# A two-layer graph and expert program on eight cores: expert shares spread by 128-row products, moments of few tiles by the aggregate instruction, the second half's weight product moved into the first expert's blocks

## The chip, the cores and the metric

The program runs on the 8 cores of one Trainium2 chip, each computing 512 of the 4096 rows; a core receives all inputs it needs, rotated so that its own rows come first, and there is no exchange between cores. The time is that of the slowest core, in microseconds (us) on the device. Engines: PE is TensorE (PEld its weight loads), DVE is VectorE, ACT is ScalarE, POOL is GpSimd, SP issues the transfers.

## What is computed

Four layers in a row, each added to its input; N = 4096, D = 128. `_layernorm` has no learned scale.

```python
x = x + L0_gnn(layernorm(x), x2, adj, ...)   # (adj @ x1), (adj @ x2), x (2 + eps), 3 relu layers each, merged by Wm
x = x + L0_ffn(layernorm(x), ...)            # router weight per row; the top N/2 - 1 rows get gelu(x w1) w2 times their weight
x = x + L1_gnn(layernorm(x), adj, W, B)      # weights = where(adj < 1, exp(-2 (1/adj - 1)**2), 0); weights @ (x W + B)
x = x + L1_ffn(layernorm(x), ...)            # E = 8 experts, hidden 512, top 2 per row:
#   gate = x Wg.T + bg; p = softmax(top 2)
#   out += combine[:, e] * (relu(x W1[e].T + b1[e]) W2[e].T + b2[e])   for e in 0..7
```

Every core computes the first two layers for all rows (the third needs them all) and the third and fourth for its own 512.

## The kernel before, in words

Each engine's program is written by hand in order; engines are tied by semaphores (`wait_ge`, `then_inc`). Products with float32 accuracy are made of three passes over high and low parts (`split3`, lines 1212 to 1214).

**First pass.** For each of 8 chunks of 512 rows (NC = 8), 16 units of the adjacency are loaded, split by ACT (`ahi`, L559) and DVE (`alo`, L814) and multiplied. The graph layers, the merge and the residual of a chunk run between the units of the next one. `residual(c)` on DVE adds the merged bank and takes the statistics of four tiles (`bn_stats`, L847). For chunks 1 to 7 `stats_of` makes the moments with `bn_aggr` (L853) and POOL the rsqrt. The last, `residual(NC)`, is followed on DVE itself by `moments(CT)` (CT = 4 tiles), `rsqrt_start` and three Newton rounds (L777 to L786), `norm` (L857) and the router's weights (`router`, L872).

**The feed-forward layer and the search.** PE runs `ffn_up` and `ffn_down` of the 8 chunks. In the same stretch DVE searches the limit of the top rows, four bits at a time: it makes 15 counts of a row (L1040, L1041, L1004), PE sums them over the rows by a small product (`count(n)`, L1337 and L1335), DVE takes a digit of the sums (L1044 to L1046). Count n stands at a fixed place of PE's order, every fourth block (COUNT_FROM, COUNT_STEP), so PE stands still there if DVE isn't ready. POOL meanwhile makes the low parts of the next chunk's input (`zp_low`, L467) and sums rows (`with_ffn`, L476). ACT evacuates, scales and turns. Then DVE finishes the choice (`select`, L1090), ACT norms (L692), and PE does the neighbour products (`neighbours`, L1389) for its 512 rows, in two halves of 256 (`HALF`). POOL's `place_ones` writes the pattern of ones that ACT copies to `pick` (L697), which stands in ACT's order ahead of `sum_out`.

**Third layer's end, per half h.** `sum_out(h)` on ACT evacuates the gathered sum (L701), `weighted(h)` on PE multiplies it by the weights (L1403) onto the residual in bank 6, DVE's `stats` and `rsqrt` norm two tiles (L807, `moments`, L777 to L786, L1121), `normed_turn(h)` on PE turns them (L1410), ACT and DVE make high and low parts (L706, L1124). PE's order around it is:

```python
            half_up(0, 0)
            weighted(1)
            half_up(1, 0)
            half_down(0, 0)
            half_down(1, 0, range(0, 2))
            normed_turn(1)
            half_down(1, 0, range(2, HB))
            half_up(0, 1)
```

`half_up(e, h)` is expert e's first product for half h in HB = 4 blocks, `half_down` its second; ACT makes the hidden rows and their high parts for half 0 (`first_half`, L714, L716), POOL the low parts (L521). Then come the gate product (L1508), the choice of two experts on DVE (`choose`, `combine_weights`) and the transposes of the combine weights (L1515).

**Experts.** From there on PE does per expert a share, `expert_up` and `expert_down`, 24 products of 512 columns and the share. `expert_share(e)` (L1483) spreads row e of the combine weights, high and low part, over all 128 partitions: `pick[:, e, :]`, 16 rows with ones in rows e and E + e, times `cTs`, 16 rows x 512. DVE makes three of four hidden blocks (L1135), the last block's low part (`last_low`, L1143) and the sums (L1181, L1185), ACT the high parts, POOL three low parts (L531). The result is summed in bank 6 (L1534) and stored.

Of the kernel before, what the change touches and what calls it, by code (L numbers as in the profile page):

```python
# [23 lines left out]
def build_program(nc, adj_tiles, x_in, x2_in, wpack_in, rows_in, moe_w1_in, moe_w2_in, sens_dram, parts_dram, out, cols, first_cols, rows):  # L24
# [3 lines left out]
    f32, f32r, bf16 = mybir.dt.float32, mybir.dt.float32r, mybir.dt.bfloat16  # L28
    i32, u32 = mybir.dt.int32, mybir.dt.uint32
    ALU = mybir.AluOpType  # L30
# [42 lines left out]
    with ctx:  # L73
        def sb(name, shape, dt=f32):
            return ctx.enter_context(nc.sbuf_tensor(name, shape, dt))

        def sem(name):
            return ctx.enter_context(nc.semaphore(name))

        def under(name, shape):  # L80

            with ExitStack() as early:
                return early.enter_context(nc.sbuf_tensor(name, shape, f32r))
# [11 lines left out]
        mparts = under("mparts", [P, 4, CW])  # L95
        pick = under("pick", [2 * E, E, P])
        hT = sb("hT", [P, HB, CW])
# [101 lines left out]
        zlo = sb("zlo", [P, CW], f32r)  # L199
        cTs = sb("cTs", [2 * E, CW], f32r)  # L200
        w2hi = sb("w2hi", [P, E, HB, D], f32r)
# [76 lines left out]
        gate_done, diff_ready, exp_ready, comb_ready = sem("gate_done"), sem("diff_ready"), sem("exp_ready"), sem("comb_ready")  # L278
        cT_done, cT_ready, cb_done, cb_ready = sem("cT_done"), sem("cT_ready"), sem("cb_done"), sem("cb_ready")
        up2_done, hhi_ready, hfull_ready, hlo_ready = sem("up2_done"), sem("hhi_ready"), sem("hfull_ready"), sem("hlo_ready")  # L280
# [111 lines left out]
        def _(pool):  # L392
# [112 lines left out]
            def place_ones():  # L505

                pool.wait_ge(xa_used, T)
                for half, buf in enumerate((outt, x3)):
                    own.link(pool.memset(buf[0:2 * E, :, :], 0.0))
                    own.link(pool.affine_select(out=buf[0:2 * E, :, :], in_=buf[0:2 * E, :, :], compare_op=ALU.not_equal, fill=1.0,  # L510
                                                base=-half * E // 2, pattern=[[-1, E // 2], [0, P]], channel_multiplier=1))
                    pool.affine_select(out=buf[0:2 * E, :, :], in_=buf[0:2 * E, :, :], compare_op=ALU.not_equal, fill=1.0,
                                       base=-E - half * E // 2, pattern=[[-1, E // 2], [0, P]], channel_multiplier=1).then_inc(ones_placed, 1)
# [21 lines left out]
        def _(act):  # L535
# [159 lines left out]
            for half, buf in enumerate((outt, x3)):  # L695
                act.wait_ge(ones_placed, half + 1)
                act.activation(pick[:, half * E // 2:(half + 1) * E // 2, :], buf[0:2 * E, :, :], ACT.Copy).then_inc(pick_ready, 1)  # L697

# [60 lines left out]
            act.wait_ge(cT_done, 1)  # L759
            act.activation(cTs[:, :], bank[7][0:2 * E, :], ACT.Copy).then_inc(cT_ready, 1)  # L760
            for e in range(E):
# [10 lines left out]
        def _(dve):  # L772
# [20 lines left out]
            def moments(n, bn=bn6, a=0):  # L793
# [9 lines left out]
                                                  op0=ALU.mult, op1=ALU.add))  # L803

            def stats(src, n):
                for k in range(n):
                    own.do(dve.bn_stats(bn6[:, k, :], src(k)))  # L807
                own.wait()
                moments(n)

# [172 lines left out]
            own.wait()  # L983
            moments(CT)
            rsqrt_start(mv[:, 0:CT, 1], CT)
# [223 lines left out]
        def _(pe):  # L1209
# [229 lines left out]

            def half_up(e, h):  # L1440
                pe.wait_ge(w1_in[e // EG], 32)
                pe.wait_ge(zlo_ready, h + 1)
                for k in range(HB):

# [51 lines left out]


            half_up(0, 0)
            weighted(1)
            half_up(1, 0)  # L1500
            half_down(0, 0)
# [106 lines left out]
```

## Time and profile before

| | |
|---|---|
| median of 3 runs | 586.46 us (586.19, 586.46, 601.64) |
| the profiled execution's own time | 588.12 us |
| its span, slowest core (core 1) | 586.4 us, mean granted clock 0.985 |
| spans of cores 0, 2 to 7 | 580.8, 580.8, 579.1, 581.3, 579.7, 580.1, 580.2 us |
| busy share of the span on core 1 | PE 94%, PEld 75%, DVE 72%, ACT 60%, POOL 30% |
| chain that ended last | PE 68%, DVE 14%, DMA 6%, ACT 5%, POOL 3% |

The profiled execution's time has 1.7 us around its span. Core 1 is 5.1 to 7.3 us longer than the others, all of it before 430 us. A row of a timeline reads: start in us, length in us, engine, line, operation, result<-inputs, their shapes, how many; in brackets the idle time of the engine before it and who ended that. Where several are merged (x8) the length runs from the first's start to the last's end. PE's products overlap, so their pace is the distance of the starts and not the length. The granted clock is a share of 2.4 GHz.

### The profile page before, as it was taken

The numbers are of one execution on the slowest core, as the hardware profiler recorded it, in microseconds if no ns is written. First come the engines' busy times: TensorE is split into PE (matmuls) and PEld (weight loads), VectorE is DVE, ScalarE is ACT, GpSimd is POOL, SyncE is SP. The second block draws the span as 40 slices with busy tenths as digits, with TensorE's granted clock in tenths as the row PEclk, the third lists the DMA queues.
The fourth block names the chain that finished last, engine by engine and source line by source line (L and its number), as shares of the span: only waits on it lengthen the run. The fifth ranks groups of instructions, "written<-read, shape, count | busy, mean of one in ns | idle before, by whom it ended". The sixth has DMA issues, their size and how long they took to land.

```text
span 586.4 us, 7137 instructions; the slowest of 8 cores (579.1 to 586.4 us)
## 1 busy us (share of the span) xinstructions
PE 553.1 (94%) x2461; PEld 439.7 (75%) x2461; DVE 422.4 (72%) x803; ACT 349.8 (60%) x513; POOL 175.5 (30%) x170
## 2 busy tenths in 40 slices
PE   2698989999999999899999999999998999998997
PEld 2477868887888888688888888888764666887775
DVE  4474778669868866786896686565659688847886
ACT  4767476648658655665775654464254667646653
POOL 4777933104004000400300140030212322214683
PEclk9989999999999999799999999999999999998999
DMA  8985889998898989959887878573079402900000
GB/s 244 321 232 193 246 262 253 295 280 252 253 280 277 242 264 279 226 164 294 305 250 205 307 234 261 193 227 142 2 216 312 190 1 90 327 15 1 2 1 18
DMA packets 36868, 119.53 MB, mean 204 GB/s; under 512 B 3936, under 2 KB 4704, under 8 KB 36704
## 3 DMA queue, kind: packets, MB, share of 16 engines
q1 hardware_dynamic: 36832, 119.08, 66.5%
q8 instruction: 19, 0.31, 0.2%
q14 instruction: 17, 0.14, 0.1%
HBM read 102.03 MB, written 17.04 MB: 203 GB/s over the span
## 4 chain that ended last, share of the span: by engine, by line
PE 68%; DVE 14%; DMA 6%; ACT 5%; POOL 3%; issue 2%; SPq 1%; ACTq 0%; POOLq 0%; DVEq 0%
PE bank L1212 20%; PE bank L1213 19%; PE bank L1214 19%; DMA raw<-adj_tiles_dram 6%; DVE alo L814 3%; PE bank L1257 2%; ACT ahi L559 2%; PE bank L1290 2%; PE bank L1389 2%; ACT hT L549 2%; DVE XU L1090 1%; DVE mparts L901 1%; PE bank L1247 1%; DVE rs_t L785 1%; POOL rs_y L417 1%
## 5 line engine op out<-in xcount | busy, mean ns | idle before, releaser
L814 DVE TENSOR_TENSOR alo<-raw,ahi 128x1024 fp32r<-128x1024 f32 x128 | 169.9, 1332 | 109.1 <-ACT ahi L559 108.7
L1212 PE MATMUL bank<-ahi,xhi 128*128 128x512 f32 x512 | 204.9, 400 | 16.7 <-DVE alo L814 16.7
L559 ACT ACTIVATE ahi<-raw 128x1024 fp32r<-128x1024 f32 x128 | 134.8, 1057 | 134.6 <-PE bank L1214 98.2
L1213 PE MATMUL bank<-alo,xhi 128*128 128x512 f32 x512 | 202.1, 395 | 0.0
L1214 PE MATMUL bank<-ahi,xlo 128*128 128x512 f32 x512 | 201.3, 393 | 0.0
L1212 PEld LDWEIGHTS bank<-ahi,xhi 128*128 128x128 f32 x512 | 97.7, 191 | 39.8 <-DVE alo L814 18.3
L1214 PEld LDWEIGHTS bank<-ahi,xlo 128*128 128x128 f32 x512 | 97.7, 191 | 21.1
L1213 PEld LDWEIGHTS bank<-alo,xhi 128*128 128x128 f32 x512 | 97.7, 191 | 20.9 <-issue 0.7
L484 POOL TENSOR_TENSOR phi<-stage,cp 128x512 fp32r<-128x512 f32 x16 | 21.1, 1321 | 134.7 <-DMA stage<-moe_w_dram 134.7
L460 POOL TENSOR_SCALAR rs_v<-mv 128x4 f32<-128x4 f32 x7 | 3.4, 481 | 144.7 <-DVE mv L853 144.7
L531 POOL TENSOR_TENSOR hlo<-hfull,hhi 128x512 fp32r<-128x512 f32 (+1 forms) x24 | 31.5, 1340 | 16.1 <-ACT hhi L732 16.0
L486 POOL TENSOR_TENSOR plo<-stage,phi 128x512 fp32r<-128x512 f32 x16 | 29.5, 1846 | 1.3
L1389 PE MATMUL bank<-wt,VM 128*128 128x256 f32 x128 | 28.6, 380 | 1.1 <-ACT VM L692 1.0
L1290 PE MATMUL bank<-hT,wp 128*128 128x512 f32 x64 | 29.5, 599 | 0.0
L628 ACT ACTIVATE ms<-bank,wp 128x512 f32<-128x512 f32 x42 | 27.6, 673 | 1.9 <-PE bank L1214 1.9
L901 DVE TENSOR_TENSOR mparts<-ms,mparts 128x512 fp32r<-128x512 f32 x28 | 28.0, 1038 | 0.0
L1389 PEld LDWEIGHTS bank<-wt,VM 128*128 128x128 f32 x128 | 23.9, 190 | 5.1 <-issue 2.1
L467 POOL TENSOR_TENSOR zp<-zT,zp 128x512 fp32r<-128x512 f32 x8 | 10.4, 1297 | 46.3 <-ACT zp L586 46.3
L1212 PE MATMUL bank<-mparts,gparts 128*128 128x512 f32 x42 | 17.7, 422 | 5.8 <-DVE mparts L901 5.8
L595 ACT ACTIVATE hT<-bank,wp 128x512 f32<-128x512 f32 x32 | 19.9, 711 | 3.5 <-PE bank L1214 3.5
L831 DVE SCALAR_TENSOR_TENSOR sens<-sens 128x1024 f32<-128x1024 f32 x16 | 19.5, 1219 | 3.3 <-DMA sens<-adj_tiles_dram 3.3
L837 DVE SCALAR_TENSOR_TENSOR sens<-sens 128x1024 f32<-128x1024 f32 x16 | 20.6, 1286 | 0.0
(232 smaller groups left out, 809.0 us busy)
## 6 DMA issues: line engine op xcount, KB each, us to landing
raw<-adj_tiles_dram SPq DMA_DIRECT2D x128, 512.0 KB, 6.2
sens<-adj_tiles_dram SPq DMA_DIRECT2D x16, 512.0 KB, 9.1
sens_dram<-sens SPq DMA_DIRECT2D x16, 512.0 KB, 6.7
wt<-sens_dram SPq DMA_DIRECT2D x8, 1024.0 KB, 11.1
stage<-moe_w_dram SPq DMA_DIRECT2D x16, 256.0 KB, 10.1
parts_dram<-phi SPq DMA_DIRECT2D x16, 256.0 KB, 5.1
parts_dram<-plo SPq DMA_DIRECT2D x16, 256.0 KB, 6.5
w1hi<-parts_dram SPq DMA_DIRECT2D x4, 512.0 KB, 21.2
```

The costliest lines, as they stand in the source:

```text
L484: pool.tensor_tensor(hi, src, zero, ALU.add).then_inc(whi_ready, 1)
L486: pool.tensor_tensor(lo, src, hi.bitcast(f32), ALU.subtract).then_inc(wlo_ready, 1)
L531: pool.tensor_tensor(hlo[e % 2][:, k, h], hfull[e % 2][:, k, h], hhi[e % 2][:, k, h].bitcast(f32), ALU.subtract).then_inc(hlo_ready, 1)
L559: act.activation(ahi[n % R1][:, :], raw[n % A1][:, :], ACT.Copy).then_inc(hi_ready, 1)
L628: act.activation(ms[:, b, :], bank[2 + b][:, :], ACT.Relu, bias=wp[:, a:a + 1]).then_inc(m_ready, 1)
L814: dve.tensor_tensor(alo[n % R1][:, :], raw[n % A1][:, :], ahi[n % R1][:, :].bitcast(f32), ALU.subtract).then_inc(lo_ready, 1)
L901: dve.tensor_tensor(mlo[b], ms[:, b, :], mhi[b].bitcast(f32), ALU.subtract).then_inc(mlo_ready, 1)
L1212: pe.matmul(dst, whi, mhi, start=start, stop=False)
L1213: pe.matmul(dst, whi, mlo, start=False, stop=False)
L1214: return pe.matmul(dst, wlo, mhi, start=False, stop=stop)
L1290: pe.matmul(down_bank(f)[:, :], wp1[:, a:a + D], hidden(f)[:, k, :], start=k == 0, stop=k == HB - 1).then_inc(down_done, 1)
L1389: last = pe.matmul(bank[(2, 0)[h]][:, HALF[h]], VM[:, i * CT + t, :], wt[i][:, t, HALF[h]], start=i == 0 and t == 0, stop=i == NC - 1 and ...
```

## The change

Three edits, made together.

1. `pick` gets 128 rows instead of 16, and so does `cTs`. POOL clears `cTs` first (`cT_cleared`) and fills the ones over 128 rows; rows 16 and up stay zero. ACT copies 128 rows of the pattern, and writes rows 0 to 15 of `cTs` as before. The share product then contracts over 128 rows.
2. `few_moments(n)` takes the place of `moments(n)` in `stats` (two tiles, twice) and after `residual(NC)` (four tiles): one `bn_aggr` for each tile and one wait, for six operations over all tiles with their waits.
3. `weighted(1)` stands after the first two of the four blocks of `half_up(0, 0)`.

```diff
-        pick = under("pick", [2 * E, E, P])
+        pick = under("pick", [P, E, P])
...
-        cTs = sb("cTs", [2 * E, CW], f32r)
+        cTs = sb("cTs", [P, CW], f32r)
...
             def place_ones():
 
+                pool.memset(cTs[:, :].bitcast(f32), 0.0).then_inc(cT_cleared, 1)
                 pool.wait_ge(xa_used, T)
                 for half, buf in enumerate((outt, x3)):
-                    own.link(pool.memset(buf[0:2 * E, :, :], 0.0))
-                    own.link(pool.affine_select(out=buf[0:2 * E, :, :], in_=buf[0:2 * E, :, :], compare_op=ALU.not_equal, fill=1.0,
+                    own.link(pool.memset(buf[:, :, :], 0.0))
+                    own.link(pool.affine_select(out=buf[:, :, :], in_=buf[:, :, :], compare_op=ALU.not_equal, fill=1.0,
...
-                act.activation(pick[:, half * E // 2:(half + 1) * E // 2, :], buf[0:2 * E, :, :], ACT.Copy).then_inc(pick_ready, 1)
+                act.activation(pick[:, half * E // 2:(half + 1) * E // 2, :], buf[:, :, :], ACT.Copy).then_inc(pick_ready, 1)
...
-            act.activation(cTs[:, :], bank[7][0:2 * E, :], ACT.Copy).then_inc(cT_ready, 1)
+            act.wait_ge(cT_cleared, 1)
+            act.activation(cTs[0:2 * E, :], bank[7][0:2 * E, :], ACT.Copy).then_inc(cT_ready, 1)
...
+            def few_moments(n):
+                for k in range(n):
+                    own.do(dve.bn_aggr(mv[:, k, :], bn6[:, k, :]))
+                own.wait()
+
             def stats(src, n):
                 for k in range(n):
                     own.do(dve.bn_stats(bn6[:, k, :], src(k)))
                 own.wait()
-                moments(n)
+                few_moments(n)
...
             own.wait()
-            moments(CT)
+            few_moments(CT)
             rsqrt_start(mv[:, 0:CT, 1], CT)
...
-            def half_up(e, h):
+            def half_up(e, h, blocks=range(HB)):
...
-                for k in range(HB):
+                for k in blocks:
...
-            half_up(0, 0)
+            half_up(0, 0, range(0, 2))
             weighted(1)
+            half_up(0, 0, range(2, HB))
```

The lines of the changed file are 1 to 8 higher than those of the file before. On DVE, after the last residual (`bn` are the statistics, `mv` mean and variance, `rs_v` the rsqrt's input), before:

```order
L847 BN_STATS bn<-x 128x6 x4
L796 TENSOR_TENSOR mv<-bn 128x4
L797 TENSOR_TENSOR rs_t<-bn 128x4
L798 TENSOR_TENSOR rs_y<-bn 128x4
L799 TENSOR_SCALAR mv<-mv 128x4
L800 SCALAR_TENSOR_TENSOR rs_y<-rs_y 128x4
L802 SCALAR_TENSOR_TENSOR mv<-rs_t,rs_y 128x4
L777 TENSOR_SCALAR rs_v<-mv 128x4
```

and in the changed program, at the same place of DVE's order:

```order
L854 BN_STATS bn<-x 128x6 x4
L809 BN_AGGR mv<-bn 128x2 x4
L779 TENSOR_SCALAR rs_v<-mv 128x4
L780 TENSOR_SCALAR rs_t<-rs_v 128x4
L781 TENSOR_SCALAR rs_y<-rs_t 128x4
```

Six operations became one for each of the four tiles; what follows is the same. At the two halves' statistics it is two aggregates for six operations.

On PE, at the start of the first expert (`zhi`, `zlo` with `w1hi`, `w1lo` are its blocks, three products each; `hT` with `wp` is the weight product of the second half), before, from the second block on:

```order
L1212 MATMUL bank<-zhi,w1hi 128x256
L1213 MATMUL bank<-zlo,w1hi 128x256
L1214 MATMUL bank<-zhi,w1lo 128x256
L1212 MATMUL bank<-zhi,w1hi 128x256
L1213 MATMUL bank<-zlo,w1hi 128x256
L1214 MATMUL bank<-zhi,w1lo 128x256
L1212 MATMUL bank<-zhi,w1hi 128x256
L1213 MATMUL bank<-zlo,w1hi 128x256
L1214 MATMUL bank<-zhi,w1lo 128x256
L1403 MATMUL bank<-wp,hT 128x128 x2
```

and changed, likewise from the second block on:

```order
L1219 MATMUL bank<-zhi,w1hi 128x256
L1220 MATMUL bank<-zlo,w1hi 128x256
L1221 MATMUL bank<-zhi,w1lo 128x256
L1410 MATMUL bank<-wp,hT 128x128 x2
L1219 MATMUL bank<-zhi,w1hi 128x256
L1220 MATMUL bank<-zlo,w1hi 128x256
L1221 MATMUL bank<-zhi,w1lo 128x256
```

The weight product moved ahead of two blocks, six products; nothing else on PE changed its place.

On POOL, `place_ones` (`outt` and `x`, which is x3, hold the pattern), before:

```order
L476 TENSOR_TENSOR x<-XU,VM 128x512
L509 MEMSET outt 16x512
L510 AFFINE_SELECT outt<-outt 16x512
L512 AFFINE_SELECT outt<-outt 16x512
L509 MEMSET x 16x512
L510 AFFINE_SELECT x<-x 16x512
L512 AFFINE_SELECT x<-x 16x512
```

and changed:

```order
L476 TENSOR_TENSOR x<-XU,VM 128x512
L507 MEMSET cTs 128x512
L510 MEMSET outt 128x512
L511 AFFINE_SELECT outt<-outt 128x512
L513 AFFINE_SELECT outt<-outt 128x512
L510 MEMSET x 128x512
L511 AFFINE_SELECT x<-x 128x512
L513 AFFINE_SELECT x<-x 128x512
```

One operation was added, ahead of POOL's wait for DVE's last statistics, and six have 128 rows.

## Rows read from the trace of the kernel before

**Rows 1.** PE at the first two counts of the search, timeline
```profile
448.03 0.18 PE L1337 MATMUL bank<-cnt,ones 128*128 128x15 bf16 x1 [1.01 <-DVE cnt L1004]
...
452.95 0.18 PE L1337 MATMUL bank<-cnt,ones 128*128 128x15 bf16 x1 [1.36 <-DVE cnt L1004]
```

**Rows 2.** DVE, timeline, from the moments of the last residual to count 1
```profile
437.18 1.31 DVE L796 TENSOR_TENSOR mv<-bn 128x4 f32<-128x4 f32 x1
...
439.14 0.17 DVE L777 TENSOR_SCALAR rs_v<-mv 128x4 f32<-128x4 f32 x1
...
449.08 1.18 DVE L1046 SCALAR_TENSOR_TENSOR Thi<-digit,Thi 128x1 f32<-128x1 f32 x1
450.29 1.22 DVE L1040 TENSOR_SCALAR thr<-steps,Thi 128x15 f32<-128x15 f32 x1
```

**Rows 3.** POOL, timeline, of the same stretch
```profile
437.17 1.30 POOL L467 TENSOR_TENSOR zp<-zT,zp 128x512 fp32r<-128x512 f32 x1 [7.14 <-ACT zp L586]
...
448.95 1.29 POOL L467 TENSOR_TENSOR zp<-zT,zp 128x512 fp32r<-128x512 f32 x1 [7.18 <-ACT zp L586]
```

**Rows 4.** aggregates on DVE and POOL beside them, timeline, early on
```profile
35.66 0.65 DVE L823 BATCH_NORM_AGGREGATE mv<-bn 128x2 f32<-128x6 f32 x8
...
34.59 1.67 POOL L417 TENSOR_TENSOR rs_y<-rs_v,mhalf 128x8 f32<-128x8 f32 x1
```

**Rows 5.** POOL, then DVE, timeline, the statistics of the second half
```profile
524.84 6.43 POOL L521 TENSOR_TENSOR hlo<-hfull,hhi 128x256 fp32r<-128x256 f32 x8 [16.30 <-ACT hhi L716]
...
525.36 0.50 DVE L807 BATCH_NORM_STATS2 bn<-bank 128x6 f32<-128x128 f32 x2 [2.77 <-PE bank L1403]
...
532.11 0.73 DVE L1121 TENSOR_SCALAR z<-bank,mv,rs_y 128x128 f32<-128x128 f32 x2
```

**Rows 6.** PE, timeline, from the turn of the first half to the gate product
```profile
521.33 0.38 PE L1410 MATMUL bank<-ident,z 128*128 128x128 f32 x2
...
523.09 0.47 PE L1212 MATMUL bank<-zhi,w1hi 128*128 128x256 f32 x1
...
524.71 0.60 PE L1403 MATMUL bank<-wp,hT 128*128 128x128 f32 x4
...
532.57 0.79 PE L1410 MATMUL bank<-ident,z 128*128 128x128 f32 x2 [2.24 <-DVE z L1121]
...
534.45 0.45 PE L1212 MATMUL bank<-zhi,w1hi 128*128 128x256 f32 x1
...
536.69 0.95 PE L1508 MATMUL bank<-wp,zT 128*128 128x8 f32 x8
```

**Rows 7.** core 1 by stretch: length, busy (x) by engine, PEclk, DMA share, GB/s
```profile
436.00:453.50 17.50, 15.13 (x59) 9.30 (x58) 16.20 (x50) 10.15 (x20) 5.12 (x4) 1.00 0.99 300
...
533.00:537.00 4.00, 4.00 (x23) 4.00 (x23) 1.85 (x4) 1.60 (x4) 0.63 (x1) 0.59 0.00 0
...
544.00:581.00 37.00, 36.89 (x157) 27.52 (x158) 31.78 (x40) 23.31 (x39) 27.27 (x18) 1.00 0.00 1
```

**Rows 8.** PE, timeline, around the share product of expert 1
```profile
549.09 0.39 PE L1214 MATMUL bank<-zhi,w1lo 128*128 128x512 f32 x1
549.41 0.50 PE L1483 MATMUL bank<-cTs,pick 16*128 16x512 f32 x1
...
550.17 0.39 PE L1213 MATMUL bank<-hlo,w2hi 128*128 128x512 f32 x1
```

**Rows 9.** DVE, timeline, the last low part of expert 2
```profile
550.24 1.49 DVE L1143 TENSOR_TENSOR hlo<-hfull,hhi 128x512 fp32r<-128x512 f32 x1
```

**Rows 10.** PEld, timeline, the last products of the program
```profile
580.86 0.97 PEld L1534 LDWEIGHTS bank<-ident,acc 128*128 128x128 f32 x8 [0.46 <-DVE acc L1185]
```

**Rows 11.** POOL and ACT, timeline: last select, early select, copy to pick
```profile
507.92 0.62 POOL L512 TENSOR_SCALAR_AFFINE_SELECT x<-x 16x512 f32<-16x512 f32 x1
...
1.85 0.29 POOL L403 TENSOR_SCALAR_AFFINE_SELECT ident<-ident 128x128 f32<-128x128 f32 x1 [0.15 <-POOL iota8i L401]
...
513.09 0.61 ACT L697 ACTIVATE pick<-outt 16x512 fp32r<-16x512 f32 x1
```

More of the change, by code:

```diff
@@ L278, in build_program @@
         gate_done, diff_ready, exp_ready, comb_ready = sem("gate_done"), sem("diff_ready"), sem("exp_ready"), sem("comb_ready")
-        cT_done, cT_ready, cb_done, cb_ready = sem("cT_done"), sem("cT_ready"), sem("cb_done"), sem("cb_ready")
+        cT_cleared, cT_done, cT_ready, cb_done, cb_ready = sem("cT_cleared"), sem("cT_done"), sem("cT_ready"), sem("cb_done"), sem("cb_ready")
         up2_done, hhi_ready, hfull_ready, hlo_ready = sem("up2_done"), sem("hhi_ready"), sem("hfull_ready"), sem("hlo_ready")
@@ L505, in place_ones @@
             def place_ones():
+                pool.memset(cTs[:, :].bitcast(f32), 0.0).then_inc(cT_cleared, 1)
                 pool.wait_ge(xa_used, T)
                 for half, buf in enumerate((outt, x3)):
-                    own.link(pool.memset(buf[0:2 * E, :, :], 0.0))
-                    own.link(pool.affine_select(out=buf[0:2 * E, :, :], in_=buf[0:2 * E, :, :], compare_op=ALU.not_equal, fill=1.0,
+                    own.link(pool.memset(buf[:, :, :], 0.0))
+                    own.link(pool.affine_select(out=buf[:, :, :], in_=buf[:, :, :], compare_op=ALU.not_equal, fill=1.0,
                                                 base=-half * E // 2, pattern=[[-1, E // 2], [0, P]], channel_multiplier=1))
-                    pool.affine_select(out=buf[0:2 * E, :, :], in_=buf[0:2 * E, :, :], compare_op=ALU.not_equal, fill=1.0,
+                    pool.affine_select(out=buf[:, :, :], in_=buf[:, :, :], compare_op=ALU.not_equal, fill=1.0,
                                        base=-E - half * E // 2, pattern=[[-1, E // 2], [0, P]], channel_multiplier=1).then_inc(ones_placed, 1)
```

## The prediction

> **What bounds the kernel now.** I read the spans of the cores first (the table of times): core 1 ends last at 586.4 us and the other seven between 579.1 and 581.3, so whatever makes core 1 late lies ahead of the change, and the tail that the change touches runs alike on all eight. The busy shares and the chain of waits say PE (94% busy, the table again), but an average over the span says little of the tail. So I went through the timelines by engine, from the end of the first pass on, looking only for places where PE stands still or is slow. There are four. At the two first counts of the router's search PE waits 1.01 and 1.36 us for DVE [rows 1]. At the turn of the second half's normed rows it waits 2.24 us for DVE, and after that the granted clock is 0.59 on average over four microseconds, between its levels of 1.2 and 2.4 GHz [rows 6, 7]. In the expert loop it never idles, but each product that spreads a share is surrounded by slow spacing [rows 8]. The fourth, a wait for the combine weights ahead of their transposes, is not touched. Each edit answers one of the first three.
>
> **Moments by the aggregate, at the count.** The old moments of residual 8 are six small DVE operations with three waits. The first began at 437.18 and took 1.31 us, since POOL's subtraction ran from 437.17 to 438.47; the rsqrt began at 439.14 [rows 2, 3]. Four aggregates take its place. Eight of them took 0.65 us while a POOL operation of two inputs ran beside them (35.66 in 34.59 to 36.26), so I price four at 0.38 us and don't let POOL hold them up [rows 4]. They end at about 437.6; the next small operation, the rsqrt's first, then runs into the same POOL subtraction and ends with it at 438.5. Its successor starts at 438.5, where before it was 439.14 + 0.20 = 439.34: DVE is 0.8 us ahead. (Were the aggregates held like the old first operation, to 438.5, the gain would be 439.14 - 438.8 = 0.3.)
> The Trainium skill, page "SBUF — State Buffer", section "Who interferes with whom", says that a DVE instruction contends with GpSimd only if it has two SBUF inputs or runs in a mode with two ports; the aggregate has one input of 6 elements, so by this rule the 0.8 stands, and the trace agrees (0.65 us for eight beside POOL).
>
> What is late next: PE had waited 1.01 us at count 0, so 0.2 is left. At count 1 the lead grows. DVE's two operations at 449.08 and 450.29 took 1.18 and 1.22 us because POOL's subtraction began at 448.95 and another followed it; ops of this size take 0.17 when free [rows 2, 3]. POOL's start hangs on ACT and PE's earlier turn, not on DVE, so it stays. Moved up by 0.8, DVE's first one starts at 448.3 and the second at 448.5, both ahead of POOL: some 2 us of holding goes, and the answer is there before PE asks. So PE's 1.36 us vanish too [rows 1]. Term a = 0.8 + 1.36 = 2.2 us. Bounds: 0.3 + 0.2 if the lead isn't enough to slip in front of POOL, 2.4 if both waits go wholly. After count 2 PE runs without a gap in both, and what follows is released by PE or DVE, so the lead stays until the neighbour products.
>
> **Moments and the weight product in the second half.** In the first half the same edit is free of effect: PE turns those rows at 521.33, behind 24 neighbour products that it runs anyway, half a microsecond after DVE had them [rows 6]. In the second, the weight product at 524.71 now stands behind two of the four blocks of the first expert: twelve products took 523.09 to 524.71, and two blocks without the slow first one are worth 6 x 0.12 = 0.7 us [rows 6]. The gathered sum that it needs must have left its bank by then: ACT has one short copy ahead of that, so I take it as just there; a miss costs what it misses. The two later blocks come 0.4 us later than now, to about 524.8 and 525.2. They go by way of ACT to POOL, which takes 0.80 us for a block and gets to the third at 526.4 [rows 5], so this costs nothing.
> DVE's chain then runs from 524.6 instead of 525.36. It is held by POOL, whose eight subtractions of 0.80 us (524.84 to 531.27) let through about two small operations each: from 525.36 to the scaling at 532.11 DVE needed 6.75 us [rows 5]. With two aggregates (0.2 us) for six operations, the rsqrt's twelve begin at 525.4; the releases at 525.6, 526.4, 527.2, 528.0, 528.9 and 529.7 pass two each, and the scaling starts at 529.9: 2.2 us earlier. PE's own queue ended at 530.33, so it waits no more there. Then transposes, ACT's copy and DVE's low part follow as before (scaling at 532.11 to the next block at 534.45 is 2.34 us), but the two last low parts of POOL (to 531.27) come first; I get the block at 532.1, 2.35 us earlier [rows 6].
> The clock: its 0.59 follows the 2.24 us of idle PE; the two waits at the counts, 1.01 and 1.36 us, left it at 1.00 [rows 1, 7]. With gaps of at most 0.4 left, I expect 2.4 GHz throughout: twelve products from the block at 534.45 to the gate at 536.69 took 2.24 us, at full clock 12 x 0.12 = 1.44 [rows 6]. That gives the gate product 2.35 + 0.8 = 3.15 us. But then DVE meets POOL's low parts of the second half inside its choice of experts, where before they had just ended: one hold of up to 0.73, I take 0.55. Term b = 2.6 us. Bounds: 1.2 if the clock drops again and holds cost 0.6 more in the chain; 3.2 without the hold.
>
> **Shares with 128 rows.** From the last product before a share (549.09) over the 16-row one (549.41) to the second after it (550.17) PE took 1.08 us, where three spacings of 0.23 are 0.69 [rows 8]: each passage costs 0.39. There are eight shares, the last two adjacent, so seven passages = 2.7 us if 128-row products run like their neighbours. The order of PE's products doesn't change, only their shape.
> The Trainium skill pulls two ways. Page "TensorEngine Tiling (Array Packing)", section "Key Properties", says changing the tiling mode drains the engine; by this the 0.39 goes. Page "TensorE: Matmul & The Clock Gate", section "Why this matters for your kernels", says one product of K=32 takes the time of one of K=128; read alone it makes this edit worth nothing, the first rival below.
> Not all of the 2.7 arrives. Expert 2's last low part is done by DVE at 551.73 [rows 9], and PE wants it eight products after 550.17, at 552.01 [rows 8]; two passages ahead of it bring PE there 0.77 earlier, so PE waits and keeps 0.23. At the end PE's weight load waited 0.46 us for DVE's sum already [rows 10], so the last passage gives about 0.1. Term c = 0.23 + 4 x 0.39 + 0.1 = 1.9 us, between 0 and 2.7. From 544 to 581 DVE is busy 31.8 of 37.0 us and POOL 27.3, part of it in holds [rows 7]; with 2 us less both still fit.
> The cost: POOL fills 128 rows instead of 16 and clears one tile more. A select of 128 rows x 128 took 0.29 us, one of 16 rows x 512 0.62 [rows 11]: the elements of a row set the time, not the rows, so the fill costs what it did, and its end at 508.54 has 4.5 us until ACT copies at 513.09. The added clear (bounds: the 0.29 and the 0.62 of these rows) runs while POOL waits for DVE anyway.
>
> **Sum.** 2.2 + 2.6 + 1.9 = 6.7 us. The profiled execution took 588.12 us (span 586.4), so it would take 581.4; the median is 586.46, and less 6.7 it is **579.8 us**. By the bounds the gain is 1.7 to 8.3, most of it between 3.5 and 8.
>
> **Rivals.**
> 1. The slow spacing isn't the rows' doing (it could be the wait on a semaphore ahead of each share). For: the share's weight load never overlaps, put down to issue. Against: other waits that were long met cost no spacing. Then c = 0: 586.46 - 4.8 = 581.7.
> 2. POOL's lock takes the second-half gain: DVE's chain slips by one subtraction, PE idles over a microsecond, the clock falls again. b is then 1.2 and the time 586.46 - 5.3 = 581.2. For: the chain's eight holds; against: the slots counted above leave 0.2 us.
> 3. Slower: POOL's fills grow with the rows. Six of them at 0.62 and a little between are some 4 us, and ACT's copy of them stands in front of its copy of the gathered sum, so beyond 4 + 4.5 = 8.5 us every further one is on the path. At eight times the time they last 32 us: 24 us late, 586.46 - 6.7 + 24 = 604. Against it stand the two selects [rows 11].
> 4. Core 1's extra 5.6 us isn't there in the new program: 574.2 with the same edits.
>
> **How the numbers follow.** Forecast 0.62; rival 1 0.12, rival 2 0.15, rival 3 0.04, rival 4 0.07. The first three lie between 578 and 583.5; I give 575.8 to 584 as the range. A measurement of this kernel tells about 2%, 11.7 us, from no change. Faster by more needs rival 4 or the top of every bound: 0.07. Slower by more is rival 3: 0.04. Within: 0.89.
>
> **What would show it.** Waits of PE at counts 0 and 1 under 0.3 us; the second half's weight product within 1 us of the first block of expert 0, the scaling within 6 us of it, no idle of PE over 1 us ahead of the turn, and a clock of 1.00 behind it; shares spaced 0.23 on both sides and 5.7 us apart; fills of POOL of 0.5 to 0.7 us each. Wrong if aggregates are held by POOL, if the clock still halves, if shares keep 0.4, or if ACT waits for the fills.

## The result and the profile after

The changed kernel took 580.41 us, median of 5 runs (580.09 to 582.25), where the kernel before took 586.46. The ratio is 0.990, with a 95% interval of 0.988 to 0.992. The forecast was 579.8 us, a change of less than 2%. Some executions of either kernel run some per cent longer, with a lower granted clock on one half of the chip, and the ratios and means given here leave them out.

The spans of the cores come first, because core 1 stood out before.

```profile
core 0: 578.7 us, clock 0.991
core 1: 574.1 us, clock 0.994
...
core 3: 570.9 us, clock 0.994
...
```

Core 1 is now one of the shorter ones and core 0 ends last. What makes one core late lies in the first 430 us, which the change leaves alone: the start of DVE's last residual add differs by 8 us between the cores of one profile, and which core is last changes from profile to profile. A span therefore says little about an edit worth 2 us. Behind that add, however, the eight cores run nearly alike. So I read starts of operations on each core and took medians over the eight. Four starts cut the tail in three stages: DVE's residual add of the last chunk, the first half's weight product, the transposes of the combine weights, and the last group of PE's products (the second eight of the sixteen final sums). These are the numbers of every comparison below; the table has them for every kernel that was run.

| kernel (median of eight cores, us) | add to weight product | to transposes | to last products | sum |
|---|---|---|---|---|
| before | 80.13 | 28.39 | 37.79 | 146.31 |
| changed | 77.84 | 26.28 | 36.18 | 140.30 |
| shares only | 80.15 | 28.39 | 36.18 | 144.72 |
| moments at the count only | 77.78 | 29.82 | 37.78 | 145.38 |
| moments in the statistics only | 80.10 | 27.89 | 37.79 | 145.78 |
| weight product only | 80.10 | 28.03 | 37.79 | 145.92 |
| before, wait filled with products | 80.09 | 27.87 | 37.79 | 145.75 |
| changed, shares of 64 rows | 77.83 | 26.27 | 37.84 | 141.94 |
| changed, shares of 32 rows | 77.83 | 26.27 | 37.87 | 141.97 |
| changed, weight product after one block | 77.82 | 25.83 | 36.18 | 139.83 |
| changed, transposes covered | 77.85 | 26.37 | 36.93 | 141.15 |
| the last two together | 77.83 | 25.92 | 36.93 | 140.68 |
| and share 1's copy ahead | 77.84 | 25.91 | 35.75 | 139.50 |
| changed, once more | 77.88 | 26.27 | 36.18 | 140.33 |

The change gives 2.29 + 2.11 + 1.61 = 6.01 us, and the measured medians differ by 6.05. That these agree so closely is in part luck. In run 11 the spans of all eight cores are on record for every execution of both kernels: averaged, the changed kernel is 6.8 us shorter (0.9 either way), where its stages give 5.98. Run 5 shows a likely source of the rest, the clock.

**The count stage.** DVE's timeline of core 0 (start, duration, line, operation) beside POOL's answers to [rows 2, 3].

```profile
435.43 0.38 DVE L809 BATCH_NORM_AGGREGATE mv<-bn 128x2 f32<-128x6 f32 x4
435.84 0.90 DVE L779 TENSOR_SCALAR rs_v<-mv 128x4 f32<-128x4 f32 x1
...
446.56 0.16 DVE L1053 SCALAR_TENSOR_TENSOR Thi<-digit,Thi 128x1 f32<-128x1 f32 x1
446.75 0.23 DVE L1047 TENSOR_SCALAR thr<-steps,Thi 128x15 f32<-128x15 f32 x1
```

```profile
435.41 1.31 POOL L467 TENSOR_TENSOR zp<-zT,zp 128x512 fp32r<-128x512 f32 x1 [7.14 <-ACT zp L587]
...
447.22 1.63 POOL L467 TENSOR_TENSOR zp<-zT,zp 128x512 fp32r<-128x512 f32 x1 [7.17 <-ACT zp L587]
```

The four aggregates took 0.38 us although POOL's subtraction ran beside all of them; the next small operation was held until it ended (435.41 + 1.31 = 436.72). At count 1 the two operations that had taken 1.2 us each now take 0.16 and 0.23, ahead of POOL at 447.22. PE's two counts, which answer to [rows 1]:

```profile
445.51 0.18 PE L1344 MATMUL bank<-cnt,ones 128*128 128x15 bf16 x1 [0.22 <-DVE cnt L1011]
...
448.90 0.18 PE L1344 MATMUL bank<-cnt,ones 128*128 128x15 bf16 x1
```

0.22 and 0.00 us of waiting where 1.01 and 1.36 were.

**The second half.** DVE's chain from the statistics to the scaling, then POOL beside it, then its PE neighbours, all of core 0, answer to [rows 5, 6].

```profile
520.67 0.50 DVE L814 BATCH_NORM_STATS2 bn<-bank 128x6 f32<-128x128 f32 x2 [2.08 <-PE bank L1410]
521.20 0.25 DVE L809 BATCH_NORM_AGGREGATE mv<-bn 128x2 f32<-128x6 f32 x2
521.48 0.17 DVE L779 TENSOR_SCALAR rs_v<-mv 128x2 f32<-128x2 f32 x1
521.69 0.73 DVE L780 TENSOR_SCALAR rs_t<-rs_v 128x2 int32<-128x2 int32 x1
...
522.66 0.57 DVE L786 SCALAR_TENSOR_TENSOR rs_t<-rs_y 128x2 f32<-128x2 f32 x1
...
526.53 0.73 DVE L1128 TENSOR_SCALAR z<-bank,mv,rs_y 128x128 f32<-128x128 f32 x2
```

```profile
520.85 6.41 POOL L522 TENSOR_TENSOR hlo<-hfull,hhi 128x256 fp32r<-128x256 f32 x8 [16.29 <-ACT hhi L717]
```

```profile
520.00 0.63 PE L1410 MATMUL bank<-wp,hT 128*128 128x128 f32 x4
...
527.00 0.65 PE L1417 MATMUL bank<-ident,z 128*128 128x128 f32 x2 [0.66 <-DVE z L1128]
...
530.12 0.95 PE L1516 MATMUL bank<-wp,zT 128*128 128x8 f32 x8
```

From the weight product to the scaling 6.53 us pass, 0.9 less than before, and the product itself stands 0.7 us earlier. Six operations of the chain are held (0.73, then 0.57 and more), each up to the end of one of POOL's subtractions. PE waits 0.66 us, not 2.24, and the window behind the turn has a clock of 1.00 where [rows 7] had 0.59:

```profile
527.00:531.00 4.00, 3.74 (x29) 3.38 (x29) 1.95 (x5) 2.00 (x6) 0.99 (x3) 1.00 0.00 0
```

**The shares.** PE around share 2, which answers to [rows 8]:

```profile
545.70 0.50 PE L1219 MATMUL bank<-hhi,w2hi 128*128 128x512 f32 x1 [0.37 <-DVE hlo L1150]
...
546.27 0.40 PE L1221 MATMUL bank<-hhi,w2lo 128*128 128x512 f32 x1
546.50 0.39 PE L1490 MATMUL bank<-cTs,pick 128*128 128x512 f32 x1
546.73 0.39 PE L1219 MATMUL bank<-zhi,w1hi 128*128 128x512 f32 x1
...
552.20 0.40 PE L1490 MATMUL bank<-cTs,pick 128*128 128x512 f32 x1
```

0.23 us on either side, 5.70 to the next share. Just ahead stands the wait for expert 2's last low part, 0.37 us. POOL's fills on 128 rows (start, duration) were as quick as those on 16 [rows 11]:

```profile
494.93 0.53 POOL L507 MEMSET cTs<- 128x512 f32 x1
...
501.09 0.64 POOL L511 TENSOR_SCALAR_AFFINE_SELECT outt<-outt 128x512 f32<-128x512 f32 x1
```

### The profile page after: what moved, and what is told of

It is laid out like the page before. It is cut to its first block, busy times and chain, and to the rows that moved or that the text cites. A ratio compares the mean times of both kernels' runs of the same rounds, so it can differ in the third digit from the quotient of the medians.

```text
span 578.7 us, 7130 instructions; the slowest of 8 cores (570.9 to 578.7 us)
## 1 busy us (share of the span) xinstructions
PE 548.6 (95%) x2461; PEld 438.5 (76%) x2461; DVE 420.3 (73%) x793; ACT 349.9 (60%) x513; POOL 174.6 (30%) x171
## 4 chain that ended last, share of the span: by engine, by line
PE 68%; DVE 15%; ACT 5%; POOL 4%; DMA 3%; issue 2%; SPq 0%; ACTq 0%; DVEq 0%; POOLq 0%
PE bank L1219 20%; PE bank L1221 19%; PE bank L1220 19%; DMA raw<-adj_tiles_dram 3%; PE bank L1264 3%; DVE alo L821 2%; PE bank L1297 2%; ACT ahi L560 2%; ACT hT L550 2%; PE bank L1396 2%; DVE XU L1097 1%; DVE mparts L908 1%; POOL rs_y L417 1%; POOL xlo L430 1%; PE bank L1254 1%
## 5 line engine op out<-in xcount | busy, mean ns | idle before, releaser
L484 POOL TENSOR_TENSOR phi<-stage,cp 128x512 fp32r<-128x512 f32 x16 | 22.5, 1403 | 134.7 <-DMA stage<-moe_w_dram 134.7
L486 POOL TENSOR_TENSOR plo<-stage,phi 128x512 fp32r<-128x512 f32 x16 | 26.1, 1632 | 1.3
L550 ACT ACTIVATE hT<-XU,nmr,rs_y 128x128 f32<-128x128 f32 x32 | 13.2, 484 | 12.0 <-POOL nmr L419 12.0
L838 DVE SCALAR_TENSOR_TENSOR sens<-sens 128x1024 f32<-128x1024 f32 x16 | 19.5, 1219 | 0.0
```

Source lines behind the costliest of these rows:

```text
L486: pool.tensor_tensor(lo, src, hi.bitcast(f32), ALU.subtract).then_inc(wlo_ready, 1)
L550: act.activation(hT[:, g % 4, k * D:(k + 1) * D], XU[:, t, :], ACT.Identity, bias=nmr[:, t:t + 1], scale=rs_y[:, t:t + 1]).then_inc(x1n_r, 1)
```

## The experiments

The first four put one part of the change alone into the kernel before. Their ratios to before are given, but their intervals overlap and are about as wide as the effects; the stages decide. In all runs the edit is shown by its main lines.

**1. Shares of 128 rows alone.** `pick`, `cTs` and the fills have 128 rows and `cTs` is cleared; nothing else of the change.

```
-        pick = under("pick", [2 * E, E, P])
+        pick = under("pick", [P, E, P])
```

> The kernel before with the shares of 128 rows alone. Theory (the 16-row product costs 0.39 us per passage): shares spaced 0.23 us from both neighbours, share to share 5.7 instead of 6.1 us, 1.6 to 1.9 us less from the transposes of the combine weights to the end, time 0.3% below before; PE waits of 1.01 and 1.36 us at the counts and 2.24 us at the turn stay. Rival (the wait on a semaphore ahead of the share costs it): spacing stays 0.3 to 0.4, 0.0 us less. Rival (the fills of POOL grow with the rows): ACT's copy of pick waits and the time grows by many us.

Measured: ratio 0.997 (0.994 to 1.000). The first two stages are those of before to 0.02 us, the third is 1.61 shorter, share to share 5.72 against 6.09. All the semaphores ahead of the shares are still there, so the rival that blamed them falls. Both copies of pick are early enough, so the rival of the slow fills falls too.

**2. Aggregates at the count alone.**

```
             residual(NC)
             own.wait()
-            moments(CT)
+            few_moments(CT)
```

> The kernel before with aggregates for the moments of residual 8 alone. Theory (DVE's lead of 0.8 us lets it slip in front of POOL's next subtraction, so it grows to 2.2): PE waits at counts 0 and 1 under 0.3 us each instead of 1.01 and 1.36, 2.2 us less from the count stage to the first weight product, nothing given back later; the turn's wait stays 2.24 us. Rival (aggregates are held by POOL like the old first operation): 0.3 to 0.5 us less. Rival (the search is paced by something later, the lead is given back by count 9): 0 us at the first neighbour product.

Measured: ratio 0.995 (0.993 to 0.997). PE waits 0.21 and 0.00 at the two counts, the first stage is 2.35 us shorter, and the wait at the turn is still 2.25. So far the theory. But I had expected nothing to be given back, and in this profile the second stage is 1.43 us longer than before. The windows of core 1, where before the clock was low for 3.4 us:

```profile
516.00:520.00 4.00, 2.15 (x14) 1.57 (x13) 3.59 (x13) 2.44 (x7) 3.08 (x5) 1.00 0.01 4
522.00:526.00 4.00, 4.00 (x21) 4.00 (x21) 1.78 (x4) 1.97 (x5) 1.54 (x3) 0.50 0.00 0
526.00:530.00 4.00, 4.00 (x19) 4.00 (x20) 2.99 (x19) 2.60 (x6) 0.74 (x2) 0.50 0.00 0
531.00:534.00 3.00, 3.00 (x16) 2.39 (x15) 2.83 (x11) 0.35 (x1) 0.95 (x2) 1.00 0.00 0
```

(After the length, busy time with counts of PE, PEld, DVE, ACT and POOL, then the granted clock.) The clock stayed at 1.2 GHz, its 0.50, for 10.2 us, although PE was busy from the turn on. It did so on four cores; on three more it was low for 6.8 us, and on one for 3.4 as on all eight cores of before. The same wait of PE therefore has a price that differs from core to core. What goes with the price is where the low clock began: on the four cores 0.6 to 0.9 us ahead of the turn, on the three 2.0 to 2.1 us behind it, and wherever it lasted 3.4 us, in before and in runs 1 to 4, between 0.5 ahead and 1.7 behind. What sets that start stays open.

It is not this kernel, however. Over all executions on that chip the mean granted clock was 0.990 for this kernel (96 readings of a core) and 0.990 for before (256 readings), so before meets the dear cases too, and its first profile caught only the cheap one. The mean span of the cores was 2.6 us shorter than before's (0.6 either way), which is the count stage's 2.35 with nothing given back.

**3. Aggregates in the statistics alone** (both halves).

```
                     own.do(dve.bn_stats(bn6[:, k, :], src(k)))
                 own.wait()
-                moments(n)
+                few_moments(n)
```

> The kernel before with aggregates in the statistics of the gathered rows alone (both halves), the weight product where it was. Theory: first half nothing; second half four small operations fewer in a chain that POOL paces with two per 0.8 us, so the scaling 1.2 to 1.6 us earlier, PE's wait ahead of the turn 0.7 to 1.0 us instead of 2.24 and, since 1.36 us left the clock alone, clock 1.00 behind it, worth another 0.8; less one hold in the choice of experts: 1.5 to 2.0 us of the 2.1 that both edits of the second half give together. Rival (each edit simply shortens the chain, the clock has no part): 1.3 us here and 0.8 in the run with the weight product alone, and the same clock row as before in both.

Measured: ratio 0.997 (0.995 to 0.999). From the weight product to the turn 7.06 us on six cores and 6.48 on two, for 7.86; the first half is unchanged (9.00 us from weight product to weight product). PE waits 1.43 to 1.47 us on the six and 0.87 on the two. The clock is the surprise. Two cores of this profile:

```profile
526.92 0.64 PE L1415 MATMUL bank<-ident,z 128*128 128x128 f32 x2 [0.86 <-DVE z L1126]
...
528.00:531.00 3.00, 2.93 (x14) 2.66 (x13) 1.55 (x4) 1.08 (x3) 0.43 (x1) 0.50 0.00 0
```

```profile
529.89 0.65 PE L1415 MATMUL bank<-ident,z 128*128 128x128 f32 x2 [1.46 <-DVE z L1126]
...
530.00:534.00 4.00, 3.74 (x29) 3.39 (x30) 1.85 (x5) 2.10 (x6) 0.83 (x2) 1.00 0.00 0
```

Core 6 waited 0.86 us and its clock fell; core 7 waited 1.46 and kept it. In all it fell on six of the eight. The gain is 0.50 us in the median, not 1.5 to 2.0, and between -0.4 and 1.9 by core. The waits at the counts, of 1.36 us, had left the clock up, and I had taken a wait of that length to be harmless; at the turn it is not.

**4. The weight product behind two blocks alone.**

```
-            half_up(0, 0)
+            half_up(0, 0, range(0, 2))
             weighted(1)
+            half_up(0, 0, range(2, HB))
```

> The kernel before with the second half's weight product behind two of the four blocks of expert 0 alone, the six old operations of the moments kept. Theory: the chain starts 0.76 us earlier and keeps its 6.75 us, PE's wait ahead of the turn is 1.5 us, between the 1.36 that left the clock at 1.00 and the 2.24 that halved it; 0.5 to 0.8 us less if the clock still falls, 1.3 to 1.6 if not. Rival (simple sum): 0.8 us. With the run of the aggregates alone the two should add up to more than the 2.1 us of both together if the clock stays up in both, to less if it falls in both.

Measured: ratio 0.998 (0.996 to 1.000). The product is 0.72 us earlier, but the chain is 0.32 longer (7.72 for 7.40 to the scaling), PE's wait 1.86, the clock fell on seven of eight cores, and 0.36 us arrive at the transposes, less than either range that I gave. Parts 3 and 4 alone make 0.50 + 0.36 = 0.86 us; together they make 2.11. Of the missing 1.25 us, 0.38 is there at the scaling already: measured from the first weight product it comes 1.58 us earlier with both, but 0.81 and 0.39 with one alone, since the holds fall otherwise. The other 0.87 lies behind the scaling, where with both no core's clock fell. The cores whose clock stayed up with one edit alone agree: two in run 3 gained 1.35 and 1.91 us and one in this run 0.92, where the medians are 0.50 and 0.36.

**5. The wait filled.** To part the clock from the chain, the kernel before got 17 products into an idle bank in front of the turn.

```
             half_down(1, 0, range(0, 2))
+            filler(17)
             normed_turn(1)
...
+            def filler(n):
+                for _ in range(n):
+                    pe.matmul(bank[7][:, HALF[0]], w1hi[:, 0, 0:P], zhi[:, HALF[0]], start=True, stop=True)
```

> The kernel before, with 17 products of 256 columns (0.12 us each, 2.0 us) put in front of the second half's turn, that write a bank which nobody reads: PE works through the 2.24 us that it waited, nothing else changes. Theory (the granted clock falls because PE stands still, and the removed wait bought it back): wait of PE at the turn 0.2 us, the turn itself at the same time after the weight product (7.86 us), clock 1.00 behind it on all eight cores, from the turn to the gate product 3.1 us instead of 3.8 to 4.3; transposes of the combine weights 0.6 to 0.8 us earlier. Rival (the clock falls by the load of the program at that place, not by the wait): clock 0.50 for 3.4 us or more as before, no gain, or a loss from the added work. Rival (the fillers hold up something): the turn later than 7.86 us.

Measured: ratio 0.998 (0.995 to 1.001), stages as expected on all eight cores. PE waits 0.23 us; the turn comes 7.89 us after the weight product, 0.03 later than before.

```profile
528.01 0.65 PE L1410 MATMUL bank<-ident,z 128*128 128x128 f32 x2 [0.23 <-DVE z L1121]
...
528.00:532.00 4.00, 3.73 (x29) 3.38 (x29) 1.97 (x5) 1.98 (x6) 0.71 (x2) 1.00 0.00 0
```

The gate product is 0.96 us earlier (11.02 for 11.98 after the weight product), the transposes 0.52, for 0.6 to 0.8 expected. Work that computes nothing made the kernel faster at that stage, because it kept the clock. The rest of the 0.96 goes where the prediction had put a hold: from gate to transposes 7.85 us pass instead of 7.48, and so they do in the changed kernel (7.85). A small operation in the choice of experts shows it, before (core 1) and in this run (core 0):

```profile
538.32 0.19 DVE L1154 TENSOR_TENSOR pd<-top 128x4 f32<-128x4 f32 x1
```

```profile
532.77 0.65 DVE L1154 TENSOR_TENSOR pd<-top 128x4 f32<-128x4 f32 x1
```

Over all executions the mean granted clock was 0.9945 in this run and 0.9901 for before beside it, and the mean span was 1.2 us shorter (0.7 either way). By the two clocks the average execution of before has about 0.0044 x 581 / 0.5 = 5.1 us of low clock that this run has not, an estimate; the first profile of before had 3.4. The 0.52 us is what the clock costs in the cheap case, and the average is probably more.

**6 and 7. Shares of 64 and of 32 rows** in the changed kernel, the other rows being zeros anyway.

```
-                pe.matmul(share_bank(e)[:, :], pick[:, e, :], cTs[:, :], ...
+                pe.matmul(share_bank(e)[:, :], pick[0:64, e, :], cTs[0:64, :], ...
```

> The changed kernel with shares of 64 rows (the first 64 of pick and cTs; the others hold zeros). If any product that doesn't use all 128 rows pays the passage: share to share 6.09 us as before and 1.6 us more at the end. If only small ones do: 5.72 us. If the cost grows with the rows left out: between.

> The changed kernel with shares of 32 rows. If any product that doesn't use all 128 rows pays the passage: share to share 6.09 us, the same as with 64 and with 16. If the cost is that of a row group of 16 or 32 alone: more than with 64 rows. Rival of the prediction (the semaphore): 5.72 us, since the semaphores are those of the changed kernel.

Measured: share to share 6.11 us with both, third stage 37.84 and 37.87. The passage costs the same with 16, 32 and 64 rows. PE with 32:

```profile
546.90 0.39 PE L1221 MATMUL bank<-hhi,w2lo 128*128 128x512 f32 x1
547.22 0.50 PE L1490 MATMUL bank<-cTs,pick 32*128 32x512 f32 x1
547.64 0.50 PE L1219 MATMUL bank<-zhi,w1hi 128*128 128x512 f32 x1
547.98 0.39 PE L1220 MATMUL bank<-zlo,w1hi 128*128 128x512 f32 x1
```

From the product before to the second after it 1.08 us, as in [rows 8] with 16 rows. The Trainium skill, page "TensorEngine Tiling (Array Packing)", section "Key Properties", says that a change of the tiling mode drains the engine; by this rule any of the three smaller shapes pays and 128 rows don't, and the traces agree, at 0.39 us for the way in and out.

**8. The weight product behind one block** instead of two, in the changed kernel.

```
-            half_up(0, 0, range(0, 2))
+            half_up(0, 0, range(0, 1))
             weighted(1)
-            half_up(0, 0, range(2, HB))
+            half_up(0, 0, range(1, HB))
```

> The changed kernel with the second half's weight product behind one of the four blocks of the first expert instead of two. Theory (DVE's chain paces this stage and starts when the weight product ends): ACT's copy of the gathered sum ended at 519.87 and the product would be asked at 519.6, so it starts some 0.1 us earlier than now, not 0.36, unless the copy is early; PE then waits there 0.2 us or so, and the gain is 0.0 to 0.2 us at the turn. Rival (the slots that POOL leaves decide, not the start): the turn at the same time to 0.05 us. Slower if the block moved behind it is late for POOL: POOL gets its second block at 521.6, so 0.36 us later is no loss.

Measured: 0.45 us less in the second stage, more than I gave either theory; the ratio to before, 0.988 (0.982 to 0.995), can't show it. The start moves by only 0.08, since PE waits for ACT's copy of the gathered sum. But the chain takes 6.16 us instead of 6.53. DVE and POOL of core 6:

```profile
520.42 0.17 DVE L779 TENSOR_SCALAR rs_v<-mv 128x2 f32<-128x2 f32 x1
...
520.82 0.17 DVE L781 TENSOR_SCALAR rs_y<-rs_t 128x2 int32<-128x2 int32 x1
521.03 0.68 DVE L786 SCALAR_TENSOR_TENSOR rs_t<-rs_y 128x2 f32<-128x2 f32 x1
```

```profile
519.77 0.73 POOL L522 TENSOR_TENSOR hlo<-hfull,hhi 128x256 fp32r<-128x256 f32 x1 [16.29 <-ACT hhi L717]
520.95 5.62 POOL L522 TENSOR_TENSOR hlo<-hfull,hhi 128x256 fp32r<-128x256 f32 x7 [0.44 <-ACT hhi L717]
```

The second block reaches POOL later, so POOL pauses for 0.44 us after its first subtraction, and in that pause DVE gets three small operations through where the changed kernel got one. Five holds are left of six. PE doesn't wait at the turn any more.

**9 to 11. The remaining wait, 0.8 us for the combine weights.** Run 9 puts three of four blocks of `half_down(1, 1)` ahead of the transposes, expert 3's first block ahead of share 0, and expert 2's low part between the hidden rows of expert 3. Run 10 adds the weight product behind one block.

```
             expert_up(2)
+            half_down(1, 1, range(0, KP))
             pe.wait_ge(comb_ready, 2)
...
-            half_down(1, 1)
+            half_down(1, 1, range(KP, HB))
+            expert_up(3, range(0, 1))
             expert_share(0)
...
-            hidden_full(3)
+            hidden_full(3, range(0, 1))
             last_low(2)
+            hidden_full(3, range(1, KP))
```

> The changed kernel, with three of the four blocks of expert 1's second half down in front of the transposes of the combine weights, expert 3's first block in front of share 0, and on DVE expert 2's last low part behind the first block of hidden rows of expert 3. Theory: PE's wait of 0.84 us for the combine weights goes, and expert 2's low part, for which PE waited 0.37 us, comes 1.3 us earlier, so nothing takes its place: from the gate product to the last product 0.8 to 1.2 us less (43.2 instead of 44.0). Rival: DVE and POOL pace the expert loop, PE only waits later, 0.0 to 0.3 us less, with a wait of 0.5 us or more in the loop. Rival: the later share 0 delays DVE and the loop starts late, slower by up to 0.5.

> The run before this one together with the weight product behind one block instead of two. If the two gains are independent: 0.45 us less again between the first weight product and the gate product (18.0 instead of 18.4), and 1.2 to 1.6 us less than the changed kernel in all, time 0.2 to 0.3% below it. If the loop is paced by DVE and POOL: the 0.45 stays, since DVE moves with the chain.

> The changed kernel once more, beside the two runs that build on it: 1.0% below before, stages as in its first profile to 0.05 us (weight product to weight product 8.29, to the turn 7.00, to the gate 10.13, from the transposes to the end 36.18), clock 1.00 behind the turn on all eight cores. Rival (the clock's stay was luck of the phase in one profile): low clock on some cores in this one.

Run 9 lost, where I had expected a gain of 0.8 to 1.2 us: 0.83 us more than the changed kernel from gate to end (7.94 + 36.93 for 7.86 + 36.18). The covered wait came back at share 2, on core 2:

```profile
542.98 0.50 PE L1491 MATMUL bank<-cTs,pick 128*128 128x512 f32 x1 [0.90 <-ACT ms L751]
```

Run 10 kept the 0.45 of run 8 and the loss of run 9. Run 11 repeats the changed kernel on that chip: ratio 0.987 (0.983 to 0.992), every stage within 0.04 us of its first profile, clock 1.00 behind the turn on all eight cores. The two others gave 0.987 and 0.988 beside it, so whole runs don't tell them apart.

**12. Share 1's copy ahead** of expert 3's copies on ACT, in run 10.

```
             for e in range(E):
-                if e >= 2:
+                if e >= 1:
                     share(e)
                 if e + 2 < E:
                     hidden_high(e + 2)
-                if e < 2:
+                if e < 1:
                     share(e)
```

> The run with the covered transposes and the weight product behind one block, and in it ACT's copy of share 1 in front of its copies of expert 3's hidden rows. Theory for the loss of the covered transposes (0.84 us): the split of expert 3's hidden rows on DVE held ACT's copies from 539.8 to 542.4, share 1's copy stood behind them and PE waited 0.90 us for it at share 2. With the copy in front that wait goes: from the transposes to the end 36.0 to 36.2 us instead of 36.93, share to share 5.7, so from the first weight product to the end 61.9 to 62.1, like the changed kernel with the weight product behind one block (62.01), or up to 0.4 less if the 0.84 us of the covered transposes arrive too. Rival (DVE and POOL pace the loop at its head): 36.9 us again and the wait at another place.

Measured: median 578.33 us, ratio 0.986 (0.983 to 0.989); third stage 35.75, below the 36.0 to 36.2 that I expected, so 61.66 us from the first weight product to the end for 62.46 in the changed kernel. The wait at share 2 is gone:

```profile
543.14 0.40 PE L1491 MATMUL bank<-cTs,pick 128*128 128x512 f32 x1
546.11 0.40 PE L1491 MATMUL bank<-cTs,pick 128*128 128x512 f32 x1
552.16 0.39 PE L1491 MATMUL bank<-cTs,pick 128*128 128x512 f32 x1
```

It has the shortest tail of all kernels run. By its stages it beats the changed kernel by 0.80 us; the two intervals against before overlap, so the whole time alone doesn't show that.

## Why the prediction was right, and where it was off

The total was forecast 6.7 us lower and came 6.05 lower. The forecast time was the likeliest case, and its reasons held in the main, but two of its terms were sized too high.

**Term a, 2.2 us forecast, 2.29 measured.** Every step shows: aggregates not held, the next operation held to POOL's end, the lead grown at count 1 by slipping in front of POOL, both waits of PE gone but for 0.2. Run 2 has it alone. The Trainium skill, page "SBUF — State Buffer", section "Who interferes with whom", says that a DVE instruction with at most one SBUF input and outside the modes with two ports doesn't contend with GpSimd; the trace agrees for the aggregates, four in 0.38 us beside a POOL subtraction. The next operation has one input too and was held for 0.90 us, which fits the rule only if it ran in a mode with two ports; no row shows its mode.

**Term b, 2.6 forecast, 2.11 measured.** The step that failed is the count of releases: "the releases at 525.6, 526.4, 527.2, 528.0, 528.9 and 529.7 pass two each". They do pass two each, but the first of POOL's eight subtractions ended beside the aggregates and the rsqrt's first operation, with nothing held to release. The chain is late by most of one subtraction (5.86 us from statistics to scaling for 5.3), and the sign "the scaling within 6 us" of the weight product was missed, at 6.53. That is half of rival 2: the slip came, but its wait of over a microsecond and its fallen clock did not. The clock's part was sized well against the profiles: 0.8 forecast; run 5 has 0.96 us at the gate product, and of that 0.52 at the transposes, behind a hold in the choice of experts that I had put at 0.55 and that is 0.37. The gate product, forecast 3.15 us earlier, came 2.56 earlier for the same reason as the scaling.

What the prediction didn't see is how much hung on both edits being there. It priced "clock drops again" at 0.8; run 2 shows stretches of low clock of 7 and 10 us, and runs 3 and 4 show that either edit alone keeps it up on few cores, two and one of eight. Its inference from the counts, that 1.36 us leaves the clock at 1.00, did no harm here only because the wait that was left is 0.66.

**Term c, 1.9 forecast, 1.61 measured.** The price of a passage, 0.39, is right, and that it is the rows' doing is shown by runs 1, 6 and 7; rival 1 falls. Expert 2's low part took back what was said (0.37 us of wait, 0.20 kept up to share 2 for 0.23). The term was mis-sized behind that: four passages gave 1.51 of 1.56, and the last stretch, from share 6 to the final sums, is 0.10 us longer instead of 0.1 shorter, since DVE's sum ends it (PE waits 0.29 us for it, 0.04 before).

**The cost of the fills** was nothing, as forecast: 0.53 for a clear and 0.64 for a select on 128 rows. Rival 3 falls.

**Core 1's extra time (rival 4)** isn't in the new profile, yet the total came out where the forecast had it. Core 0 is last instead. That the slowest of eight cores is late by some microseconds in the first 430 us is so in every profile here, and not always with the same core. So the rival's condition came true for core 1 and not for the program.

## What to carry to other kernels

A wait of TensorE is to be priced with what follows it: here 2.24 us of standing still was also followed by 3.4 to 10 us at half clock, and it took two edits, worth 0.50 and 0.36 us alone and 2.11 together, to get below it. Where small VectorE operations run beside GpSimd's subtractions, count the operations per release from the first subtraction on, and ask which of them needs the lock at all: one aggregate instead of several sums is a way around it. And compare stages core by core from a common start, not spans: on eight cores most of them agreed to a few hundredths, where the medians of whole runs leave more than a microsecond open. Ask of many executions too: one profile of before showed the low clock only in its shortest form.

## What was unexpected of the hardware

- The low clock at a wait of PE at the turn lasted 3.4 us on all eight cores of before, but 6.8 on one core of run 1, whose code there is the same, and up to 10.2 in run 2, with PE fully busy from the turn on; its length went with where it began. After a wait of 0.86 us it fell on one core and not on another that had waited 0.87; after 1.43 to 1.47 it fell on five of six, after 1.86 on seven of eight. At 0.67 and below it never fell at the turn, on the eight cores of nine profiles.
- A product of 16, 32 or 64 rows among those of 128 costs about 0.4 us for the passage, the same for all three.
- A later start of one POOL operation made DVE faster: 0.44 us of pause let two more small operations through and was worth 0.37 us of chain.
